# The 32 scatters of a batch spread over 27 steps

## The diff under test

Each of the 32 scatters of a batch gets a step of its own: number n of batch b goes out at step 30 + n * 27 // 32, counted from the start of iteration b + 1, so at one a step, and two in some, from step 30 of that iteration to step 24 of the next. Ahead of each scatter GpSimd waits until the first score of that step is computed (in the second stage until the gate product of the pair k - 2 is). The number of scatters and what they write stay the same.

```diff
+SCATTER_FIRST, SCATTER_STEPS = 30, 27
+
+def scatter_plan():
+    at = {}
+    for b in range(B):
+        for n in range(NT * TOPK):
+            step = (b + 1) * STEPS + SCATTER_FIRST + n * SCATTER_STEPS // (NT * TOPK)
+            at.setdefault(divmod(step, STEPS), []).append((b, n))
+    return at
+
+SCATTER_AT = scatter_plan()
...
-            def scatter(b, t):
+            def at_step(i, e):
+                if i < NB:
+                    wait(pool, s_st, 64 * i + 2 * e + 1)
+                else:
+                    wait(pool, s_g, (i - NB) * STEPS + e - 1)
+
+            def scatter(b, n):
-                g = batch_group(b)
-                if t == 0:
+                g, t = batch_group(b), n // TOPK
+                if n == 0:
                     wait(pool, s_scat, 512 * b)
                     ...
-                for k in range(TOPK):
-                    at = idx[:, b, t * TOPK + k:t * TOPK + k + 1]
-                    pool.indirect_dma_start(xsort[g][:, :], bass.IndirectOffsetOnAxis(ap=at, axis=0),
-                                            xhl_rows[:, t, :], None).then_inc(s_scat, 16)
+                pool.indirect_dma_start(xsort[g][:, :], bass.IndirectOffsetOnAxis(ap=idx[:, b, n:n + 1], axis=0),
+                                        xhl_rows[:, t, :], None).then_inc(s_scat, 16)
...
             def routing(i, e):
-                if e == 0 and has(i, 2, NB + 1):
-                    scatter(i - 2, 1)
                 if e == 2 and i + 2 < NB:
                     load_x(i + 2)
-                if e in (5, 10) and has(i, 2, NB + 1):
-                    scatter(i - 2, (5, 10).index(e) + 2)
                 if e == SLOT_NORM[0] and has(i, 1, NB):
                     rsqrt(i - 1)
                 if e == SLOT_NORM[2] and has(i, 1, NB):
                     store_x1(i - 1)
-                if e == 29 and has(i, 1, NB):
-                    scatter(i - 1, 0)
+                for b, n in SCATTER_AT.get((i, e), ()):
+                    at_step(i, e)
+                    scatter(b, n)
```

## What the kernel has to compute

```python
x = _layernorm(x + attn(x))              # x: (16, 512, 256)
# attn: q, k, v = heads(x); rope(q, k); softmax(q k^T / 4, causal) v; @ wp.T + bp

probs = softmax(x @ gate_w.T)            # 32 experts
top_w, top_idx = top_k(probs, 8);  top_w = top_w / sum(top_w)
comb = sum(one_hot(top_idx, 32) * top_w[..., None], axis=1)
for guw, dw, w_e in experts:
    g, u = split(x @ guw.T)
    acc = acc + (u * silu(g) @ dw.T) * w_e[:, None]
out = _layernorm(x + acc)
```

## The kernel as it stood

| | before |
|---|---|
| time, median of 3 runs | 2759.27 us (2753.22 to 2762.09) |
| the profiled execution's own time | 2753.9 us |
| its span | 2752.0 us |
| PE busy | 2006.8 us (73%) |
| DVE busy | 1590.3 us (58%) |
| ACT busy | 1385.0 us (50%) |
| POOL busy | 1603.9 us (58%), of which L724 533.4 us (x512) |
| chain that ended last, by engine | POOL 29%, PE 22%, issue 19%, DVE 13%, DMA 9% |

### Its profile

One profiled execution on the slowest core, in us unless ns is written; L12 is line 12 of the kernel. 1 busy time (PEld: TensorE's weight loads), 2 busy tenths in 40 slices (PEclk: granted clock), 3 DMA queues, 4 the chain that ended last, 5 costly groups with the idle time before them and its releaser, 6 DMA issues.

```text
span 2752.0 us, 52019 instructions
## 1 busy us (share of the span) xinstructions
PE 2006.8 (73%) x16429; PEld 1366.7 (50%) x16429; DVE 1590.3 (58%) x3300; ACT 1385.0 (50%) x2801; POOL 1603.9 (58%) x1252
## 2 busy tenths in 40 slices
PE   3888878888888788887776766677777776777740
PEld 2444444444444444444465654556655654565630
DVE  4766666676667766676533433334343433776768
ACT  1555555455544554544554544455555554665630
POOL 0005333553345543344568888888888888888880
PEclk8899998899999999999989988899999999888975
DMA  4457676766666665759568877789999888999996
GB/s 134 143 185 232 192 232 223 251 206 199 223 224 229 228 194 192 237 183 310 183 178 163 157 142 148 143 152 172 199 192 190 154 153 163 252 257 255 242 200 193
DMA packets 388340, 543.77 MB, mean 198 GB/s; under 512 B 47536, under 2 KB 283344, under 8 KB 387024
## 3 DMA queue, kind: packets, MB, share of 16 engines
q1 hardware_dynamic: 241200, 333.53, 39.8%
q0 software_dynamic: 121344, 178.33, 33.4%
q10 hardware_dynamic: 25536, 28.58, 3.3%
HBM read 257.95 MB, written 301.55 MB: 203 GB/s over the span
## 4 chain that ended last, share of the span: by engine, by line
POOL 29%; PE 22%; issue 19%; DVE 13%; DMA 9%; ACT 4%; SPq 2%; ACTq 0%; DVEq 0%; POOLq 0%
POOL y_sum L735 24%; PE ps L854 4%; PE ps L913 4%; POOL x_sorted L724 3%; PE ps L879 3%; DVE mn L1448 2%; PE ps L865 2%; DMA qk_parts<-pbuf 2%; PE ps L901 2%; ACT pT L1113 2%; DMA y_sum<-work,qs 1%; PE ps L799 1%; DVE qf L1421 1%; SPq L562 1%; DVE ynum L1421 1%
## 5 line engine op out<-in xcount | busy, mean ns | idle before, releaser
L1113 ACT ACTIVATE pT<-ps 128x1024 f16<-128x1024 f16 (+4 forms) x1344 | 745.3, 576 | 684.3 <-PE ps L903 369.1
L724 POOL DMA_INDIRECT x_sorted<-xhl,idx x512 | 533.4, 1042 | 384.2 <-DVE xhl L1519 232.3
L1448 DVE TENSOR_REDUCE mn<-ps 128x1 f32<-128x512 f32 (+3 forms) x704 | 423.0, 635 | 132.0 <-PE ps L881 128.0
L879 PE MATMUL ps<-ks,qs 96*128 96x512 bf16 (+3 forms) x1024 | 308.3, 334 | 119.4 <-DMA ks<-qk_parts 45.9
L967 PE MATMUL ps<-pT,gu_hi 128*128 128x256 f16 x1280 | 369.5, 289 | 16.1 <-issue 13.8
L969 PE MATMUL ps<-pT,gu_lo 128*128 128x256 f16 x1280 | 369.6, 289 | 0.0
L968 PE MATMUL ps<-pT,gu_hi 128*128 128x256 f16 x1280 | 369.6, 289 | 0.0
L901 PE MATMUL ps<-qs,ks 99*128 99x512 bf16 (+3 forms) x1024 | 308.4, 322 | 1.0 <-DMA qs<-mrow 1.0
L1027 PE MATMUL ps<-dn,vx 128*128 x640 | 185.8, 290 | 123.2 <-DVE vx L1611 67.4
L913 PE MATMUL ps<-pT,vx 128*32 128x512 f32 (+3 forms) x2048 | 210.7, 486 | 78.3 <-ACT pT L1113 78.0
L903 PE MATMUL ps<-maskk,identb 128*128 128x128 bf16 x1024 | 236.4, 233 | 0.0
(11 more groups left out here) (221 smaller groups left out, 4313.3 us busy)
## 6 DMA issues: line engine op xcount, KB each, us to landing
y_sum<-zero SPq DMA_DIRECT2D x136, 256.0 KB
qs<-x_sorted SPq DMA_DIRECT2D x115, 296.0 KB, 4.0
ks<-x_sorted SPq DMA_DIRECT2D x115, 296.0 KB, 3.8
qk_parts<-pbuf SPq DMA_DIRECT2D x64, 384.0 KB
qs<-qk_parts SPq DMA_DIRECT2D x64, 384.0 KB
ks<-qk_parts SPq DMA_DIRECT2D x64, 384.0 KB
x_sorted<-zeros_h SPq DMA_DIRECT2D x66, 296.0 KB
qk_parts<-pbuf SPq DMA_DIRECT2D x64, 256.0 KB
```

Source lines behind the costliest of these rows:

```text
L724: pool.indirect_dma_start(xsort[g][:, :], bass.IndirectOffsetOnAxis(ap=at, axis=0), xhl_rows[:, t, :], None).then_inc(s_scat, 16)
L879: mmul(ps[:, k, a * n:(a + 1) * n], qs[0:KS, r, h, tt * P:(tt + 1) * P], ks[0:KS, r, h, 0:n], start=True, stop=False)
L1113: return nc.scalar.activation(o, i, f, **k)
L1448: V.tensor_reduce(mn[:, tt, h0:h0 + nh], ps[:, odd_bank("max", at, m), 0:nh * n].rearrange("p (a n) -> p a n", a=nh), axis=AX.X, op=ALU.ma ...
```

## On the chip

The kernel now needs 0.70% more time.

| | before | after |
|---|---|---|
| time, median of 10 runs | 2760.42 us (2751.79 to 2766.40) | 2777.54 us (2774.75 to 2785.55) |
| ratio, with its 95% interval | | 1.0070 (1.0055 to 1.0085) |
| the profiled execution's own time | 2753.9 us | 2776.1 us |
| its span | 2752.0 us | 2774.2 us |
| scatters among the adds | 48 | 56 |

The kernel became slower by 17.1 us by the medians. Beside each experiment the kernel before was run again, so its median differs a little from place to place.

What follows compares the result with a forecast made beforehand. GpSimd was taken to bound the second stage but not attention. 2759 us before, plus 12.7 us at the turn and 3 us in attention, made 2775 us, with 2756 to 2798 us holding it 8 times in 10.

Steps and rivals of the forecast that it cites:

- 12.7 us for the turn: Batch 14's scatters, attention to second stage: ten more behind GpSimd's first add, 10 x 1.27 = 12.7 us.
- 3 us for attention: In attention: scatters beside the next queries' and keys' traffic and a late last scatter, against less crowding; 3 us in all.
- 10 more scatters behind the first add: Batch 14 in GpSimd's order: 16 ahead and 16 behind before, 6 ahead and 26 behind after; 1.27 us each.
- time freed ahead of the first add: Before the second stage's first add: worth little, since that add also waits for the new stage's first results; no size.
- traffic where the next queries and keys are written and loaded: In attention: scatters now run where DMA is already at 0.89 of its time; within the 3 us.
- the last scatter landing late for the split at step 26: In attention: step 24's scatter must land before the split, on which scalar and vector work wait; within the 3 us.
- The way to the other side: Attention: thinned burst delays stack loads and copies less, 1.5 us in 15 batches, 22 us, ending at 2750 us; faster 0.11.

## Review

### Why the prediction was right

The forecast was 2775 us, with 12.7 us for the turn and 3 us for attention. The measured time was 2777.5 us, a ratio of 1.0070 (1.0055 to 1.0085) to the kernel before.

**The main cause is the turn** from attention to the second stage, in which GpSimd adds up the experts' results. GpSimd is full in the whole second stage (250 us busy and 49.5 us of issue gaps in 300 us), and the change moves 8 scatters of batch 14 from ahead of its first add to behind it: 56 scatters lie among the 640 adds in place of 48; each holds GpSimd for about 1.0 us and 0.30 us of gap. With only batches 14 and 15 spread the kernel took 12.3 us more than before (ratio 1.0050, 1.0032 to 1.0068). With the same spreading but 16 scatters left ahead of the first add it took the time of before (ratio 1.0004, 0.9990 to 1.0017). So at the turn it is the number behind the first add, and nothing else of the spreading that an interval of 4 us to either side would show.

**That the size of this term came out is in part luck.** The prediction counted 10 more scatters behind the first add, 6 ahead of it in place of 16, and so 12.7 us. The trace has 8 ahead: two more stand at step k = 3, and within a step the scatters precede the adds. So the term was 8 scatters, at 1.3 us each 10.4 us, and the count two scatters, 2.5 us, too high. The stretch of the adds grew by 11.3 us in the two traces (1273.4 to 1284.7 us), but stretches with the same 48 scatters lie between 1271.5 and 1276.9 us; and the 12.3 us of the run with the turn alone have an interval of 9 to 19 us, which tells 10.4 us from 12.7 us no better. The trace of after has the first add 1.2 us later, counted from the first scatter of batch 14 (22.3 us for 21.1 us); the kernel with the turn alone has 21.0 us there, so this is no effect of the change. The prediction said rightly that time freed ahead of the first add is worth little: GpSimd idled there for 6.27, 3.26 and 3.50 us and waited for the first results.

**Attention costs more than the 3 us that were put down.** With only batches 0 to 13 spread the kernel took 7.4 us more (ratio 1.0028, 1.0014 to 1.0042). The prediction named two ways: traffic where the next queries and keys are written and loaded, and the last scatter landing late for the split at step 26. The second is there, 7.2 us of waits of ACT in eight batches, but without it nothing was won: finishing three steps earlier took these waits away, and the kernel still took 8.2 us more than before, now with longer waits of TensorE for the keys (31.9 us for 15.7 us). The first has something to it: the same 32 scatters, gated alike, over 14 steps early in a batch (30 to 11) gave a kernel faster than before (ratio 0.9973, 0.9957 to 0.9990), and over 14 steps late in it (8 to 21) one that was 31 us slower (1.0126, 1.0100 to 1.0152). Late scatters run beside the writes of the next batch's queries and keys and their reloading, on which TensorE waits at step 20 (its longest wait for the keys 7.2 us, before 4.0 us). The Trainium skill, "DMA: Bandwidth & Descriptors", section "Issuing engines are not separate DMA queues", says that DMAs started by different engines run on the same 16 DMA engines and interleave. The traces fit this: where scatters were added to the writes and loads, the DMA share of two windows of 4 us went from 0.89 and 0.37 to 1.04 and 0.72. But in the kernel with 27 steps TensorE waits less for the keys than before, 15.7 us for 29.1 us over 300 to 1370 us.

**What the prediction did not have is the pace of TensorE.** From the reciprocal root of batch 0's layernorm to that of batch 14's, the two traces with attention spread over 27 steps have TensorE busy for 965 us and idle for 205 and 206 us. The three traces with the scatters of attention in runs have it busy for 941 to 944 us and idle for 217 to 222 us. So TensorE was busy some 22 us longer with the same matmuls and waited some 14 us less, which leaves the 8 us. It ran longer at the lower of its two clock levels, 1.2 GHz: 236 and 240 us of that stretch, in runs 171 to 182 us. All runs bear this out: the mean granted clock is 0.892 with 27 steps, 0.898 before and 0.899 with the turn alone spread.

**The way to the other side came in part.** It was that the burst had been delaying the loads, and that thinning it would give back 22 us. The kernel with early scatters is faster by 7 us by its ratio. With 27 steps the waits for the keys fell too, as said, but more than what the shorter waits gave back went into slower matmuls. (Part of the shorter waiting may come of the same thing, since a slower TensorE waits less for the others.)

**What stays open** is why TensorE is granted less clock with 27 steps. The low level goes with the loss only roughly: the kernel with 24 steps, which loses as much, has 198 us of it, the early one 186 us and the late one 244 us. No run held the clock or moved it alone, so the clock may be a cause or go along with one. That the place in the batch decides is shown, and that the gates do not; how the 7 us divide between the clock, the keys and the split is not.

### What to carry to other kernels

Where an in-order engine turns from idle to full at a known point, count the side jobs on either side of that point: each one that slips past it costs its whole length, here 1.3 us, however finely it is interleaved, and what it frees ahead of the point is lost if the engine waits there for something else anyway. Spreading traffic evenly isn't an aim by itself: try where in the period it does least harm. The same scatters in the first half of a batch made the kernel 0.3% faster, in the second half 1.3% slower. And compare the main engine's busy time before and after, not its waits alone: with the same matmuls it rose here by 22 us in attention, and the waits hid it.

### What the runs showed that had not been expected

- A gate on GpSimd is free when its time has already come: the single gated scatters between adds start 0.30 us behind the instruction before them, as in a run.
- An indirect DMA holds GpSimd itself: about 1.0 us and 0.30 us of gap for a scatter, 1.57 us and 0.30 us for an add, and 640 adds with 48 scatters make some 1257 of the 1273 us of the second stage's adds. The Trainium skill, "DMA: Bandwidth & Descriptors", section "Anatomy of one DMA — SWDGE (gpsimd) path", calls the generation of descriptors a small, variable part of the fixed time of a DMA. The traces don't divide that time, and don't show what GpSimd does in its 1.0 us; but what is small in the latency of one DMA is what bounds a row of them here.
- Three profiles of kernels whose attention is alike reached the reciprocal root of batch 14 at 1367.2, 1373.1 and 1375.5 us. The pair of before and after would have charged the change with 9.1 us there, where the runs give 7.4 us.
